# Dividing each of the last three loads of a gated cross-attention block into 120 and 8 partitions

**Trace summary.** One profiled execution on the slowest core, in us unless ns is written; L12 is line 12 of the kernel. 1 busy time (PEld: TensorE's weight loads), 2 busy tenths in 40 slices (PEclk: granted clock), 3 DMA queues, 4 the chain that ended last, 5 costly groups with the idle time before them and its releaser, 6 DMA issues. The chain is left out here.

```text
span 155.3 us, 2023 instructions; the slowest of 8 cores (154.4 to 155.3 us)
## 1 busy us (share of the span) xinstructions
PE 94.8 (61%) x673; PEld 62.8 (40%) x673; DVE 89.8 (58%) x207; ACT 79.4 (51%) x117; POOL 5.0 (3%) x12
## 2 busy tenths in 40 slices
PE   0000699025999998676466565765565546775774
PEld 0000334024688887454355444643422112232353
DVE  0776898888559985646565365555654312323362
ACT  3078998138028884555554455545535324324452
POOL 2000110000000000000000000000000000030020
PEclk9999999855599999999999999999999999999999
DMA  5999999999999999999999999999999999999982
GB/s 180 223 274 331 330 342 344 340 293 319 348 319 348 331 327 335 342 335 327 342 340 344 319 342 340 338 327 335 335 323 350 338 341 326 329 326 334 325 295 81
DMA packets 8647, 49.38 MB, mean 318 GB/s; under 512 B 961, under 2 KB 1601, under 8 KB 3650
## 3 DMA queue, kind: packets, MB, share of 16 engines
q1 hardware_dynamic: 8642, 49.32, 95.9%
HBM read 48.80 MB, written 0.52 MB: 318 GB/s over the span
## 5 line engine op out<-in xcount | busy, mean ns | idle before, releaser
L299 PE MATMUL ps<-xT,w 128*128 128x256 f16 x448 | 54.3, 281 | 20.5 <-PEq L297 20.5
L346 ACT CAST w<-stage 128x1024 f16<-128x1024 int32 (+5 forms) x52 | 45.5, 879 | 39.4 <-DMA stage<-in_down 21.3
L474 DVE CAST w<-stage 128x1024 f16<-128x1024 int32 (+5 forms) x52 | 31.1, 601 | 49.7 <-DMA stage<-in_down 24.8
L299 PEld LDWEIGHTS ps<-xT,w 128*128 128x128 f16 x448 | 43.9, 100 | 31.0 <-issue 24.8
L321 PE MATMUL ps<-w,hid 128*128 128x512 f16 (+1 forms) x112 | 23.7, 354 | 13.7 <-DVE w L474 12.4
L321 PEld LDWEIGHTS ps<-w,hid 128*128 128x128 f16 x112 | 9.7, 97 | 27.5 <-DVE w L474 18.5
L401 ACT ACTIVATE silu<-gate,gs_eff 128x128 f32<-128x128 f32 x28 | 9.7, 394 | 17.7 <-DVE gate L485 17.7
L329 ACT ACTIVATE stage<-stage,x_row,der 128x1024 f32<-128x1024 f32 x8 | 9.5, 1232 | 4.7 <-DMA stage<-in_ctx 4.7
L485 DVE TENSOR_REDUCE up<-ps 128x256 f32<-128x512 f32 x14 | 9.6, 686 | 3.5 <-PE ps L299 3.1
L255 PE MATMUL ps<-ident,a_q 128*128 128x128 f16 x8 | 1.0, 308 | 15.5 <-ACT a_q L361 15.5
L266 PE MATMUL ps<-w,aT 128*128 128x512 f16 x32 | 9.6, 474 | 1.2 <-ACT aT L366 1.2
(11 more groups left out here) (69 smaller groups left out, 41.7 us busy)
## 6 DMA issues: line engine op xcount, KB each, us to landing
stage<-in_gate_up SPq DMA_DIRECT2D x28, 1024.0 KB, 22.3
stage<-in_down SPq DMA_DIRECT2D x7, 1024.0 KB, 25.4
stage<-in_ctx SPq DMA_DIRECT2D x4, 1024.0 KB, 12.6
stage<-in_down SPq DMA_DIRECT2D x5, 768.0 KB, 23.6
stage<-in_down SPq DMA_DIRECT2D x4, 384.0 KB, 16.9
stage<-in_down SPq DMA_DIRECT2D x5, 256.0 KB, 6.2
x_row<-in_x SPq DMA_DIRECT2D x1, 543.5 KB, 3.8
stage<-in_down SPq DMA_DIRECT2D x2, 192.0 KB, 8.6
```

The lines of the kernel that those rows point to most:

```text
L299: mm = pe.matmul(ps[:, 2 * g + a, j * 2 * P:(j + 1) * 2 * P], weights[:, a, k, :], xT[:, k, :, :].rearrange("p m c -> p (m c)"), start=(k ...
L346: nc.scalar.copy(w16[:, ring_slot(p), mine], stage[:, (p + CTX_SLOTS) % STAGE, mine]).then_inc(act_cast, 1)
L474: V.tensor_copy(w16[:, ring_slot(p), mine], stage[:, (p + CTX_SLOTS) % STAGE, mine]).then_inc(dve_cast, 1)
```

**Old kernel.**

| | before |
|---|---|
| median time (3 runs) | 156.46 us (156.45 to 156.94) |
| profiled execution: its time | 156.66 us |
| its span on the slowest core (2) | 155.3 us (all cores 154.4 to 155.3) |
| PE, DVE, ACT busy | 61%, 58%, 51% of the span |
| DMA | 49.38 MB, 318 GB/s over the span |
| load queue | 95.9% of 16 engines' span |
| median us from issue to landing, loads of 256 KB | 6.2 |
| one issue of a load on the sync engine, near the end | 328 ns |

**Computes.**

```python
x = x + tanh(g_xattn[0]) * matmul(fake_quant(layernorm(x)), fake_quant(ctx_4096))
h = layernorm(x)                                   # 2 x 512 tokens, H = 1024
gate_out = h @ (gate_t.astype(f32) * gate_s[:, None]).T      # gate_t, up_t: int32, 3584 x 1024
up_out   = h @ (up_t.astype(f32) * up_s[:, None]).T
hidden   = silu(gate_out) * up_out
x = x + tanh(g_ffn[0]) * (hidden @ (down_t.astype(f32) * down_s[:, None]).T)   # down_t: int32, 1024 x 3584
```

**Change tried.** Each of the last three loads becomes two DMAs, of partitions 0 to 119 and 120 to 127, which add to the same semaphore; the two casting engines wait for 32 in place of 16.

```diff
+DIVIDED = 3
+FIRST_ROWS = 120
...
+        def landed(p):
+
+            return 16 if p < PIECES - DIVIDED else 32
...
-                sp.dma_start(stage[:, slot, 0:piece_words(p)], piece_source(p)).then_inc(piece_in[p], 16)
+                if p < PIECES - DIVIDED:
+                    sp.dma_start(stage[:, slot, 0:piece_words(p)], piece_source(p)).then_inc(piece_in[p], 16)
+                    continue
+                for rows in (slice(0, FIRST_ROWS), slice(FIRST_ROWS, P)):
+                    sp.dma_start(stage[rows, slot, 0:piece_words(p)], piece_source(p)[rows, :]).then_inc(piece_in[p], 16)
...
-                act.wait_ge(piece_in[p], 16)
+                act.wait_ge(piece_in[p], landed(p))
...
-                dve.wait_ge(piece_in[p], 16)
+                dve.wait_ge(piece_in[p], landed(p))
```

**Forecast.** The prediction took the kernel to be bound by its loads, DMA engines above nine tenths busy, with TensorE nearly full too. From 156.46 us it took a gain of 0.26 us, giving 156.2 us, within 155.85 to 156.6.

**Outcome.** Change in run time: +0.79%.

The changed kernel takes 157.57 us (median of 7 runs, 157.04 to 158.45), the kernel before 156.32 us on the same occasions (7 runs, 156.14 to 156.94). The ratio is 1.0079, with a 95% interval from 1.0049 to 1.0109: it is slower, and its times scatter more.

The account below looks back on a forecast made before the run.

Parts of the forecast that it names:

- the straggler serves the last eight partitions: Last three loads: the one late DMA engine was taken to serve partitions 120 to 127, so dividing frees it of eight rows each.
- the share of 0.06 at 152.50 us: Core 0's DMA share near the end, read as one engine of 16 (0.0625) holding up loads for about a microsecond.
- 0.65 us for eight rows at 25 GB/s: Last three loads: estimated time the late engine saves per load, 16 KB of a 256 KB load.
- TensorE's pace: Last 34 matmuls: weight loads at 62 ns, then a 0.23 us wait, then 56 ns; all 34 could run at 56 ns.
- 34 x 56 ns = 1.90 us: Last matmuls with loads in early: from 150.83 to 152.73 in place of 153.09, a gain of 0.36 us at most.
- the 0.26 us taken of it: End of the kernel: gain counted out of at most 0.36 us, as earlier pieces still land late and each needs its cast.
- the path: End of the chain of waits: a load of 6.10 us, a cast, then twelve matmuls from 152.42.
- The three further issues: Sync engine: three more DMA issues of about 0.33 us, said to hide in the 6.10 us from issue to landing.
- The rival way: Last landing: late engine gets the extra rows, 2 KB a load, about 0.25 us later, 156.7 us; slower by over 0.3%: 0.07.

**Why the prediction was wrong.**

The forecast was 156.2 us, a gain of 0.26 us, most likely within 0.3%; measured were 157.57 us, a loss of 0.8%.

**The main cause.** Loads divided by partitions were served with slower packets. Of the 2 KB packets 29.5% took over 90 ns in place of 6.6%. With a DMA of 120 partitions alone for each of the last three loads the kernel took 157.75 us and 26.4% were long; with two DMAs of 64 partitions, 157.51 us and 30.5%. Divided by columns, with all 128 partitions in each DMA, it took 156.04 us and 5.6% were long; with whole loads and the eight rows a second time, 156.48 us and 6.5%. The kernel before took 156.19 us beside these four. So what costs is that a DMA holds a large part of the partitions and not all of them, not the second DMA, its issue and reports, nor the extra row on eight engines. The times are medians and the shares are of one execution each; the one of 64 and 64 partitions took only 156.08 us. So the long packets are shown for the division by partitions, and the loss too, but not that the one always brings the other. An estimate of what the packets cost: their mean rose from 97 to 105 ns, which over the 48 such rows of an engine is 0.4 us.

**How it reaches the time.** In two ways, both seen in traces. The last part of the latest load lands at 152.97 and 153.04 us in the two traces of the changed kernel, in place of 152.37: 0.6 us. (It is 151.71 with the columns divided, 152.13 with the eight rows a second time, 152.61 with 120 partitions alone, and 151.94 in the execution of 156.08 us.) And some cores run their last 28 matmuls at a granted clock of 0.50, in 3.1 to 3.2 us where the same 28 take 1.73 us at 1.00. In the trace of 157.92 us this cost the slowest core 0.8 to 0.9 us; before the fall TensorE had been busy 0.97 of the 2 us from 148 to 150. That the idle time brings the fall is argued: with the columns divided, core 2 was busy 0.97 of these 2 us too and kept 1.00. Late landings are enough without it: in the longest execution of the changed kernel, 158.45 us, the slowest core was granted 0.967 over its span, as cores are that had no fall while their last matmuls ran. How the 1.2 us divide between the two on average stays open. With further matmuls that keep TensorE busy, the division cost 0.2% (up to 0.5%), and with half as many 0.4% (up to 0.8%), but the further matmuls by themselves cost 0.9% and 0.6%.

**The step that failed: "I take it that the straggler serves the last eight partitions", and the change would free it.** It was another engine on the core that ended last, in both traces of the changed kernel. There the packets that come last in the last load are nine rows of 1 KB: eight, a report, one more and a report. So the straggler was one of the eight engines that got a row more, and the engine left out was another. In the trace of 157.10 us the last two reports of the three divided loads came 0.2 us apart, at 151.63 and 151.82, 152.38 and 152.58, 152.79 and 152.97 us, all other reports of each load 0.94 us or more ahead of them. That a single straggler holds up the last loads was right: before, on the core it was read from, the last report of the last load came at 152.31 us, 1.2 us behind the next. But the share of 0.06 at 152.50 us there, from which it was read, was already the same engine in a store.

**The price of the division itself was put at nothing.** The prediction reckoned 0.65 us for eight rows at 25 GB/s, whoever moves them and whichever partitions go together. For the straggler at the end this held: its packets still took 84 ns for 2 KB. But the new DMAs slowed other engines, and the undivided load ahead of them. Between the fifth and the fourth load from the end, neither of which is divided, the middle one of the engines' reports moved on by 0.78 us before and by 1.09 us after (mean of eight cores); it was 1.00 to 1.09 in all six traces with loads divided by partitions and 0.71 to 0.82 in the five with whole loads or columns. On the core that ended last the last undivided load landed at 151.24 us in place of 150.70: 0.54 of the 0.6 us were lost before the straggler had come to a divided load. That engines which run ahead are by then in the divided loads, while others still serve the whole one, is a likely reason and not shown.

**TensorE's pace was taken as fixed too.** The gain was bounded at 0.36 us by "34 x 56 ns = 1.90 us", which holds at a granted clock of 1.00, and the 0.26 us taken of it had no working of its own. The prediction had only rows with that clock and gave a fall of it no price.

**What held.** In the trace of 157.10 us the path is the load, the cast and twelve matmuls; in that of 157.92 us it is the last undivided load, its cast and 28 matmuls. The three further issues hide: two DMAs per load by columns cost nothing. The rival way, an extra row on the straggler for 0.25 us (0.2 us with rows of 2, 2 and 1 KB), had the sign and the right kind of engine, but extra rows beside whole loads cost 0.12% [-0.07%, 0.31%] and are not what made the loss.

**What to carry to other kernels.**

If a load of 128 partitions has to be divided, divide its columns: here that was free, while parts of the partitions, even equal halves on all 16 engines, cost 0.7%. Before relieving a straggler, find out which engine it is: the mean share does not tell it, and here only the packets and reports of the changed kernel did. And where TensorE waits for its last loads, a late load can cost more than its lateness: here 0.6 us of late landing came, in one execution, with up to 0.9 us of slower matmuls.

**What the runs showed of the hardware that was not expected.**

A load of a large part of the partitions goes with longer packets, 26 to 31% of those of 2 KB over 90 ns against 5.6 to 6.6%, and the DMA share does not show it: on the slowest cores of the changed kernel's two traces 277 and 244 GB/s at shares of 0.99 and 1.03, against 319 at 0.97 before.

TensorE's granted clock fell to 0.50 though the engine was not at rest: on the slowest core of the trace of 157.92 us it had been busy 0.97 of 2 us, then 1.08 of 2. On one core of the run with two DMAs of 64 partitions it had been busy 0.97 of 2 us as well, then 1.41 of 2; that core kept its clock, and the execution took 156.08 us, no more than before.
